# Sweep buffers that hold both heads of a pair, and the weighting at the end of each attention step

### What is the reference?

```python
    qkv = x @ w_qkv
    q, k, v = jnp.split(qkv, 3, axis=2)
    ...
    attn_score = jnp.einsum('binh,bjnh->bijn', q, k) * scale
    attn_weight = jax.nn.softmax(attn_score, axis=2)
    out = jnp.einsum('bijn,bjnh->binh', attn_weight, k)
    out = out.reshape(B, S, W)
    return out @ w_out
```

### Which lines change?

A sweep buffer now holds 512 keys of both heads of a pair instead of 1024 keys of one head. One reduction gives both maxima. The sweep matmuls of the two heads alternate with the scores, and the order of a step becomes score 0, two sweep matmuls, scores 1 and 2, two sweep matmuls, score 3, and then the weighting. The number of matmuls, reductions and exponentials is the same.

```diff
--- before.py
+++ after.py
@@ -444,16 +444,22 @@
 
 
     TURN = KT * HG
-    HALF = S // 2
     LEAD = 5
     RING = 3
-
-    def swept_before(i, tile, half):
-
-        return 2 * KT * i + 2 * tile + half + (i - 1 + (tile > 0) if i else 0)
+    PARTS = PAIRS * CT * QC // KT
+
+    def swept_before(i, kt, part):
+
+
+        return PARTS * (KT * i + kt) + part + (i - 1 + (kt > 0) if i else 0)
 
     def turned_before(i):
-        return swept_before(i + 1, 0, 1) + 1 if i < STEPS - 1 else swept_before(i, KT - 1, 1) + 1
+        return swept_before(i + 1, 0, PARTS - 1) + 1 if i < STEPS - 1 else swept_before(i, KT - 1, PARTS - 1) + 1
+
+    def place(kt, part):
+
+        n = PARTS * kt + part
+        return n // (CT * QC), n // QC % CT, n % QC
 
     with ExitStack() as ctx:
         sb = lambda name, shape, dt=F32: ctx.enter_context(nc.sbuf_tensor(name, shape, dt))
@@ -462,7 +468,7 @@
 
         k6, q6 = g.k6, g.q6
         probs = sb("probs", [P, 2, HG, CW])
-        half_max = sb("half_max", [P, KT, 2])
+        part_max = sb("part_max", [P, 2, PAIRS * CT, QC])
         row_max = sb("row_max", [P, KT])
         neg_parts = sb("neg_max_parts", [KT, MR, P], F16)
         mixed = sb("mixed", [P, CW])
@@ -471,7 +477,7 @@
         inv_rows = sb("inv_sum_rows", [P, CW])
 
         ps_score = [ps(f"ps_score{k}", [P, CW]) for k in range(RING)]
-        ps_sweep = [ps(f"ps_sweep{k}", [P, HALF]) for k in range(2)]
+        ps_sweep = [ps(f"ps_sweep{k}", [P, 2, CW]) for k in range(2)]
         ps_out = ps("ps_out", [P, CW])
 
         m_in = sem("b_m_in")
@@ -572,23 +578,24 @@
                     nc.tensor.matmul(ps_score[u % RING][:], pieces(k6, (i // QC) % 2, h, KM, slice(kt * P, (kt + 1) * P)),
                                      pieces(q6, i % 4, h, KM, slice(0, CW)), start=True, stop=True).then_inc(scored, 1)
 
-                def sweep(i, tile, half):
-                    h, t = tile // (KT // 2) * 2 + tile % 2, tile // 2 % CT
-                    n = swept_before(i, tile, half)
-                    if n >= 2:
+                def sweep(i, kt, part, s):
+
+                    n = swept_before(i, kt, part)
+                    pair, t, c = place(kt, part)
+                    if s == 1 and n >= 2:
                         pe.wait_ge(sweep_done, n - 1)
-                    for c in range(2):
-                        k0 = half * HALF + c * CW
-                        ins = nc.tensor.matmul(ps_sweep[n % 2][:, c * CW:(c + 1) * CW],
-                                               pieces(q6, i % 4, h, KR, slice(t * P, (t + 1) * P)),
-                                               pieces(k6, (i // QC) % 2, h, KR, slice(k0, k0 + CW)), start=True, stop=True)
-                    ins.then_inc(swept, 1)
+                    ins = nc.tensor.matmul(ps_sweep[n % 2][:, s, :],
+                                           pieces(q6, i % 4, 2 * pair + s, KR, slice(t * P, (t + 1) * P)),
+                                           pieces(k6, (i // QC) % 2, 2 * pair + s, KR, slice(c * CW, (c + 1) * CW)),
+                                           start=True, stop=True)
+                    if s == 0:
+                        ins.then_inc(swept, 1)
 
                 def turn_max(i):
                     n = turned_before(i)
                     pe.wait_ge(max_ready, i + 1)
                     pe.wait_ge(sweep_done, n - 1)
-                    nc.tensor.transpose(ps_sweep[n % 2][0:KT, 0:P], row_max[:], g.ident[:]).then_inc(swept, 1)
+                    nc.tensor.transpose(ps_sweep[n % 2][0:KT, 0, 0:P], row_max[:], g.ident[:]).then_inc(swept, 1)
 
                 def mix(i, kt):
                     pe.wait_ge(exped, i * TURN + (kt + 1) * HG)
@@ -607,34 +614,38 @@
                 def turn(i):
                     pe.wait_ge(m_in, 64 * (i + 1))
                     for kt in range(KT):
-                        later, tile = (i + 1, kt + LEAD) if kt < KT - LEAD else (i + 2, kt - (KT - LEAD))
-                        if tile == 0 and later < STEPS:
+                        later, step = (i + 1, kt + LEAD) if kt < KT - LEAD else (i + 2, kt - (KT - LEAD))
+                        if step == 0 and later < STEPS:
                             first_sweep(later)
-                        for h in range(2):
-                            score(i, kt, h)
+                        score(i, kt, 0)
                         if later < STEPS:
-                            sweep(later, tile, 0)
+                            sweep(later, step, 0, 1)
+                            sweep(later, step, 0, 0)
+                        score(i, kt, 1)
+                        score(i, kt, 2)
+                        if later < STEPS:
+                            sweep(later, step, 1, 1)
+                            sweep(later, step, 1, 0)
+                        score(i, kt, 3)
                         if kt > 0:
                             mix(i, kt - 1)
                         elif i:
                             mix(i - 1, KT - 1)
-                        for h in range(2, HG):
-                            score(i, kt, h)
-                        if later < STEPS:
-                            sweep(later, tile, 1)
-                        if tile == 0 and later > i + 1 and i + 1 < STEPS:
+                        if step == 0 and later > i + 1 and i + 1 < STEPS:
                             turn_max(i + 1)
 
                 pe.wait_ge(g.unit_in, 32)
                 first_sweep(0)
-                for tile in range(KT):
-                    for half in range(2):
-                        sweep(0, tile, half)
+                for kt in range(KT):
+                    for part in range(PARTS):
+                        for s in (1, 0):
+                            sweep(0, kt, part, s)
                 first_sweep(1)
-                for tile in range(LEAD):
-                    for half in range(2):
-                        sweep(1, tile, half)
-                    if tile == 0:
+                for kt in range(LEAD):
+                    for part in range(PARTS):
+                        for s in (1, 0):
+                            sweep(1, kt, part, s)
+                    if kt == 0:
                         turn_max(0)
                 for i in range(STEPS):
                     turn(i)
@@ -666,24 +677,24 @@
 
             @block.vector
             def _(dve):
-                def row_tile(i, tile):
-                    if tile == 0 and i:
+                def part_maxima(i, kt):
+                    if kt == 0 and i:
                         dve.wait_ge(max_ready, i)
-                    h, t = tile // (KT // 2) * 2 + tile % 2, tile // 2 % CT
-                    col = (h % 2) * (KT // 2) + (h // 2) * CT + t
-                    for half in range(2):
-                        n = swept_before(i, tile, half)
+                    for part in range(PARTS):
+                        n = swept_before(i, kt, part)
+                        pair, t, c = place(kt, part)
                         dve.wait_ge(swept, n + 1)
-                        nc.vector.tensor_reduce(half_max[:, col, half:half + 1], ps_sweep[n % 2][:], AX.X,
+                        nc.vector.tensor_reduce(part_max[:, :, pair * CT + t, c], ps_sweep[n % 2][:], AX.X,
                                                 ALU.max).then_inc(sweep_done, 1)
 
                 def whole_rows(i):
-                    dve.wait_ge(sweep_done, swept_before(i, KT - 1, 1) + 1)
-                    nc.vector.tensor_reduce(row_max[:], half_max[:], AX.X, ALU.max).then_inc(max_ready, 1)
+                    dve.wait_ge(sweep_done, swept_before(i, KT - 1, PARTS - 1) + 1)
+                    nc.vector.tensor_reduce(row_max[:].rearrange("p (s a) -> p s a", s=2), part_max[:], AX.X,
+                                            ALU.max).then_inc(max_ready, 1)
 
                 def cut_max(i):
                     n = turned_before(i)
-                    mt = ps_sweep[n % 2][0:KT, 0:P]
+                    mt = ps_sweep[n % 2][0:KT, 0, 0:P]
                     dve.wait_ge(swept, n + 1)
                     if i:
                         dve.wait_ge(m_in, 64 * i)
@@ -699,21 +710,21 @@
                         dve.wait_ge(inv_out, 16 * i)
                     nc.vector.reciprocal(inv[:], sums[:]).then_inc(inv_ready, 1)
 
-                for tile in range(KT):
-                    row_tile(0, tile)
+                for kt in range(KT):
+                    part_maxima(0, kt)
                 whole_rows(0)
-                for tile in range(LEAD):
-                    row_tile(1, tile)
-                    if tile == 0:
+                for kt in range(LEAD):
+                    part_maxima(1, kt)
+                    if kt == 0:
                         cut_max(0)
                 for i in range(STEPS):
                     for kt in range(KT):
-                        later, tile = (i + 1, kt + LEAD) if kt < KT - LEAD else (i + 2, kt - (KT - LEAD))
```

(7 more changed lines are left out.)

### What did one profiled run look like?

One profiled execution on the slowest core, in us unless ns is written; L12 is line 12 of the kernel. 1 busy time (PEld: TensorE's weight loads), 2 busy tenths in 40 slices (PEclk: granted clock), 3 DMA queues, 4 the chain that ended last, 5 costly groups with the idle time before them and its releaser, 6 DMA issues. The chain is left out here.

```text
span 1814.8 us, 30167 instructions
## 1 busy us (share of the span) xinstructions
PE 1595.8 (88%) x9730; PEld 705.3 (39%) x9731; DVE 1277.4 (70%) x2159; ACT 1075.1 (59%) x2007; POOL 338.8 (19%) x461
## 2 busy tenths in 40 slices
PE   6998999999999999999999999986946999999992
PEld 2431122222222222222222222212934989999982
DVE  5649888888888888888888888831557465544462
ACT  1320777777777777777777777775328434444440
POOL 7100000000000000000000000010001555555561
PEclk9985999999999999999999999998958999999996
DMA  4332000100010001000100000000340222222225
GB/s 131 94 82 78 6 9 9 21 14 9 9 26 9 9 9 26 9 9 9 26 9 9 9 9 4 5 7 19 130 148 16 33 35 35 39 38 37 37 37 152
DMA packets 68743, 63.45 MB, mean 35 GB/s; under 512 B 20229, under 2 KB 61045, under 8 KB 68645
## 3 DMA queue, kind: packets, MB, share of 16 engines
q1 hardware_dynamic: 50406, 44.84, 9.2%
q0 software_dynamic: 18240, 17.32, 5.7%
HBM read 38.57 MB, written 23.09 MB: 34 GB/s over the span
## 5 line engine op out<-in xcount | busy, mean ns | idle before, releaser
L677 DVE TENSOR_REDUCE half_max<-ps_sweep 128x1 f32<-128x1024 f32 x768 | 907.1, 1218 | 149.8 <-PE ps_sweep L582 145.7
L661 ACT ACTIVATE probs<-ps_score 128x512 f32<-128x512 f32 x1536 | 798.4, 603 | 317.0 <-PE ps_score L572 316.9
L582 PE MATMUL ps_sweep<-k_pieces,q_pieces 48*128 48x512 f16 x1536 | 478.1, 392 | 17.9 <-DVE half_max L677 14.8
L572 PE MATMUL ps_score<-q_pieces,k_pieces 50*128 50x512 f16 x1536 | 404.0, 386 | 60.5 <-ACT probs L661 54.5
L599 PE MATMUL ps_out<-probs,v_all 128*32 128x512 f32 x3072 | 411.0, 607 | 14.0 <-ACT mixed L652 10.8
L572 PEld LDWEIGHTS ps_score<-q_pieces,k_pieces 50*128 50x128 f16 x1536 | 90.9, 93 | 584.6 <-ACT probs L661 558.0
L1368 ACT ACTIVATE mixed_all<-ps_h 128x768 f32 (+1 forms) x71 | 57.5, 810 | 210.8 <-PE ps_h L1277 210.8
L582 PEld LDWEIGHTS ps_sweep<-k_pieces,q_pieces 48*128 48x128 f16 x1536 | 129.0, 96 | 125.2 <-DVE half_max L677 57.5
L1276 PE MATMUL ps_h<-e_x_t_a,mixed_all 128*128 128x128 f32 x852 | 167.4, 278 | 3.1 <-DVE e_x_t_b L1389 2.4
L556 POOL TENSOR_TENSOR mixed_all<-mixed,inv_sum_rows 128x512 f32<-128x512 f32 x23 | 29.4, 1277 | 753.3 <-DMA inv_sum_rows<-inv_sums_dram 753.3
L1277 PE MATMUL ps_h<-e_x_t_b,mixed_all 65*128 65x128 f32 x852 | 166.3, 277 | 0.0
(11 more groups left out here) (269 smaller groups left out, 1055.4 us busy)
## 6 DMA issues: line engine op xcount, KB each, us to landing
qk_parts<-qk_parts_sb SPq DMA_DIRECT2D x24, 256.0 KB, 2.1
k_pieces<-qk_parts SPq DMA_DIRECT2D x36, 128.0 KB, 4.5
q_pieces<-qk_parts SPq DMA_DIRECT2D x144, 32.0 KB, 1.9
w_all<-in_w_dram SPq DMA_DIRECT2D x8, 576.0 KB, 8.4
expert_sums<-zero_rows SPq DMA_DIRECT2D x1, 3072.0 KB, 11.2
x_rows<-x SPq DMA_DIRECT2D x8, 384.0 KB, 2.6
w_a<-in_w_dram SPq DMA_DIRECT2D x8, 384.0 KB
f_sums<-expert_sums SPq DMA_DIRECT2D x8, 384.0 KB, 5.9
```

The source lines that it names most:

```text
L572: nc.tensor.matmul(ps_score[u % RING][:], pieces(k6, (i // QC) % 2, h, KM, slice(kt * P, (kt + 1) * P)), pieces(q6, i % 4, h, KM, slice(0, ...
L582: ins = nc.tensor.matmul(ps_sweep[n % 2][:, c * CW:(c + 1) * CW], pieces(q6, i % 4, h, KR, slice(t * P, (t + 1) * P)), pieces(k6, (i // QC ...
L661: nc.scalar.activation(probs[:, kt % 2, h, :], ps_score[u % RING][:], ACT.Exp, scale=SCALE / QK_UP).then_inc(exped, 1)
L677: nc.vector.tensor_reduce(half_max[:, col, half:half + 1], ps_sweep[n % 2][:], AX.X, ALU.max).then_inc(sweep_done, 1)
```

### How fast was the old version?

| | |
|---|---|
| time, median of 3 runs | 1845.3 us (1818.79 to 1857.59) |
| time of the profiled execution | 1816.54 us |
| its span | 1814.8 us |
| TensorE matmuls busy | 1595.8 us, 88% |
| VectorE busy | 1277.4 us, 70% |
| ScalarE busy | 1075.1 us, 59% |
| sweep reductions on VectorE (line 677) | 907.1 us, idle before them 149.8 us |
| exponentials on ScalarE (line 661) | 798.4 us, idle before them 317.0 us |
| mean granted TensorE clock | 0.956 |

### What was predicted before the run?

The prediction took an in-order TensorE to hold the step before and VectorE's 2.41 us to end last after, 2.46 us with waits. Savings of 365 x 0.34 = 124 us and some 6 us led to 1712 us, range 1675 to 1775.

### Did it help?

Change in run time: -7.1%.

The changed kernel took 1712.9 us (median of 4 runs, 1698.34 to 1727.27) against 1833.36 us for the kernel before (median of 4, 1818.79 to 1857.59). The ratio is 0.9291, with a 95% interval of 0.9164 to 0.9417. The profiled execution took 1698.85 us with a span of 1697.1 us, 117.7 us less than before. Two runs of the changed kernel took about 1698 us and two, in a slower state of the chip, about 1727; the ratio compares fast runs alone, where the two medians would give 0.934.

A forecast was written before the change was run, and what follows sets the result against it.

The forecast's parts named there:

- held by an in-order TensorE: Attention loop before the change: no engine is full, and TensorE working in program order sets the 2.80 us step.
- scores 2 and 3 waited behind the last exponential: Attention step before: TensorE weighs between the score pairs, so scores 2 and 3 wait for the last exponential and 1.07 us weighting.
- the pairing removes two serial slots: Attention step: each sweep matmul beside a matmul on the other row half saves two 0.2 us TensorE slots, 0.4 us.
- a chain of 2.2 us: Attention step after: exponential 0, score 3, weighting, next score 0, about 0.6 + 0.2 + 1.0 + 0.4 us.
- VectorE's 2.41 us last: Attention step after: VectorE's 2.41 us of work ends last; with some waits at each turn, 2.46 us.
- The sum: Whole kernel: 365 sweeping steps times 0.34 us, 124 us, plus some 6 us from the last steps.
- The ways to the other side: Attention loop: a lower granted clock (about 2065 us) or a dearer reduction; slower overall was given 0.05.
- the granted clock falls: Attention loop: with less work TensorE's clock drops to 0.50, some 3.4 us a step, kernel about 2065 us.
- a dearer reduction: VectorE's two-segment reduction might take longer; each 0.1 us on it would cost 75 us.

### Why was the prediction right, and where it was not?

The forecast was 1712 us, faster, within 1675 to 1775; the kernel took 1712.9 us. That the two agree to 1 us is luck: no run took about 1713 us; the four took 1698.3, 1698.9, 1727.0 and 1727.3 us. The main cause, by the runs, is the order of the step: with the sweeps between the scores and the weighting behind all four, the loop no longer runs through the late exponentials and a sweep into the weighting. The new order alone, with the old buffers, took the mean attention step from 2.80 to 2.56 us and the kernel to 1737.2 us, a ratio of 0.942; both parts together give 2.48 us and 0.929. The timelines say what the 0.32 us are. Sweep matmuls stood on the chain before (2.72 us in a plain step on average, 2.56 in the last steps, which sweep nothing) and don't any more (2.45 with and without them): 0.16 us. The weighting in the middle made the chain longer even without sweeps, 2.56 against 2.45: 0.11 us. Where turns meet, the longest two steps fell from 3.14 and 3.67 to 2.59 and 2.83 us: 0.05 us a step.

**That the step is held by an in-order TensorE, with no engine full: right in the main.** Before, VectorE was busy 2.41 and ScalarE 2.06 us of a 2.80 us step. Neither VectorE nor the count of matmuls holds the changed kernel: halving what each reduction reads left the step at 2.45 us, and the steps without sweep matmuls took 2.45 us as well. With the weighting over half of the queries the step fell to 2.26 us, so the weighting is on the chain. In-order is too strong a word, though: with the two sweep matmuls of each buffer swapped, TensorE started the second, on the free row half, first in 656 of 768 buffers. So that run (1715.3 us, steps of 2.45 us) added no slot and says nothing of slots.

**That scores 2 and 3 waited behind the last exponential before: only nearly right.** The trace shows a chain through exponential 2, the next score 1, the sweep matmuls and the weighting, 2.82 us when the sweeps lay on score 1's row half and 2.61 otherwise. The chain through the last exponential, 2.56 us, stood just behind it. With the weighting put back into the middle of the changed kernel, every plain step was those 2.56 us.

**That the pairing removes two serial slots, 0.4 us: the size does not apply.** It was the chain and not the number of TensorE's slots that set the step; of the sweep matmuls only those between score 1 and the weighting counted, 0.05 or 0.26 us. On top of the new order the new buffers brought 0.08 us a step (2.56 to 2.48). With the weighting put back into the middle, the new buffers and the new places of the sweeps together brought 0.14 us (2.80 to 2.66, kernel 1777.2 us, ratio 0.963). This and the 0.24 us of the order alone make 0.38 and not 0.32, and can't be added: the new places of the sweeps are in both. With the order changed, what pairing buys is that the second buffer of a step fills in 0.44 instead of 0.60 us. With the old buffers VectorE waited for sweep matmuls 44 times between 700 and 900 us, 13.9 us in all; in the changed kernel 7 times between 700 and 1000 us, 1.6 us in all. The steps of 2.57 us, in which score 3 stood behind a late pair of sweep matmuls, become 2.45.

**That a chain of 2.2 us would be left, with VectorE's 2.41 us last: both sizes were off, and their order with them.** The chain is 0.48 (score 0 to exponential 0) + 0.60 + 0.05 (to score 3) + 0.32 (to the weighting) + 1.00 = 2.45 us. The prediction had 0.4, 0.6, nothing, 0.2 and 1.0: the hand-overs were too small. VectorE's limit is lower than its busy time said. When the weighting covered half of the queries, so that the chain was shorter, VectorE was busy for 198.1 of 200 us and the plain step 2.26 us, the mean 2.34. The two mistakes nearly cancelled, which is luck: a step of 2.46 us was forecast, as VectorE's 2.41 and some waits, and 2.48 came out, as a chain of 2.45 and some waits.

**The sum: close, and 12 us too large.** The prediction had 130 us: 365 steps times 0.34 us, and 6 us for the last steps. 363 steps that sweep, times 0.32 us, give 116 us, and the last 21 steps, 2.56 to 2.45 us, some 2 us; the spans of the profiled executions differ by 117.7 us and the medians by 120.5. Its base, 1845.3 us, was also 12 us above the later median of 1833.36, and the two nearly cancel (1845.3 less 130 is 1715; the forecast was put at 1712).

**The ways to the other side did not come.** One was that the granted clock falls as TensorE gets less work; it stayed at 1.00 throughout the loop, though it was 0.50 in the opening sweeps. The risk was a real one: with the weighting over half of the queries the clock fell to 0.50 in the last steps, which then took 2.90 us instead of 2.02; TensorE had been busy for 8.40 of 10 us just before. The other was a dearer reduction. The reduction over two segments took 1220 ns against 1218.

### What carries over to other kernels?

When no engine is full, write down the closed chain of one step from the timeline, start to start, with every hand-over, and sum it for the order you plan too; a second chain close behind decides how much of a gain is left. In a queue that is worked off in order, put a long operation whose inputs are already there behind the ones that feed other engines. Two changes that shorten neighbouring chains overlap in their gains, so try each alone, and look in the trace whether the trial did what it was meant to do: here one run kept a part of the order that it was to take out, and in another TensorE undid the swap.

### What was not expected of the hardware?

- The busy time of an engine that waits before each instruction overstates its limit. A reduction is recorded at 1220 ns in the changed kernel, and VectorE looks 97% busy (290.0 of 300 us, 2.40 us a step); with a shorter chain the same two reductions fitted into 2.26 us, 1.13 us apart and recorded at 1213 ns on average. The Trainium skill, page "Perfetto Trace Analysis", section "Optimizing Scalar/DVE Operations", says that the profiled latency contains a write acknowledgement that overlaps with the next instruction; these numbers agree.
- TensorE did not start matmuls strictly in the order of the program. With the two sweep matmuls of a buffer swapped, the one on the free row half started 0.01 us after score 0, ahead of the one before it in the program, in 656 of 768 buffers. Within a row half the starts stood 0.2 us apart and, in the steps looked at, in order.
- A score or sweep matmul is followed by the weighting 0.31 to 0.32 us later, though two matmuls on the same row half follow each other in 0.2 us. The runs do not show why.
- In the opening sweeps TensorE fell from 8.86 to 5.47 busy us of 10 at the granted clock of 0.50, since the pairs run side by side; the stretch got only 2 us shorter, because VectorE was full (9.93 of 10 us).
